# Edge stages of a graph network: index columns and carry rows brought by SyncE's DMA, attention in another order, roots by logarithm

### What does this kernel compute?

```python
def gt_layer(edge_index, embeds, qT, kT, vT, ln_s, ln_b):      # called twice
    rows, cols = (edge_index[0], edge_index[1])                # 25,000 edges, 50,000 nodes
    q = (embeds[rows] @ qT).reshape(-1, HEAD, hd)              # 8 heads of 16
    k = (embeds[cols] @ kT).reshape(-1, HEAD, hd)
    v = (embeds[cols] @ vT).reshape(-1, HEAD, hd)
    expAtt = jnp.exp(jnp.clip(jnp.einsum('ehd,ehd->eh', q, k), -10.0, 10.0))
    att = expAtt / (segment_sum(expAtt, rows)[rows] + 1e-08)
    out = segment_sum((att[..., None] * v).reshape(-1, d), rows) + embeds
    return (out - mu) / jnp.sqrt(var + 1e-06) * ln_s + ln_b

x = x + _L0_gnn_ref(relu(layernorm(x)), ...)                   # projection, two gt_layers, projection
# _L1_gnn_ref(relu(layernorm(x)), ...):
H = l2_normalize_rows(x)
z_local = segment_sum((H @ W_gcn)[src] * norm[:, None], dst) + b_gcn    # with a loop edge for each node
z_global = beta / n * (H @ (H.T @ H) @ W_V)
x = x + l2_normalize_rows(relu(z_local + z_global))
```

### What was edited?

In all three edge stages the integer lists lie in one tile (`c["lists"]`, by group: key, other end, target), and SyncE copies a group's columns from it into `idx` and `fidx` by DMA, three groups ahead; GpSimd waits for that load instead of copying. The row of `cm` is computed once for all edges when the lists are unpacked, stored to DRAM (`FROMROW`) and loaded a group at a time into partition 127; VectorE no longer builds `cm`. In the attention stages 1/sqrt(v) becomes exp(-0.5 ln v) on ScalarE with one activation table loaded at the start; VectorE's reciprocals for it go. The order within a step changes on VectorE, ScalarE and TensorE; in layer 2 the transposes of the normalised rows open TensorE's step, their copy `n2T` comes third on VectorE, and the block that finishes a row comes last there.

```diff
@@ unpack_lists @@
+            for l in range(2):
+                before = t["SORTED"][l * LIST + P - 1:l * LIST + P - 1 + EP, :].rearrange("(t c) k -> t c k", c=P)
+                sp.dma_start(lastT[1:HT, l, 0, :], before[0:HT - 1, 0, :]).then_inc(loaded, 16)
+                sp.dma_start(lastT[:, l, 1, :], before[HT - 1:NT - 1, 0, :]).then_inc(loaded, 16)
...
+                    o = dve.tensor_scalar(fromT[:, l, a, :], listT[:, 0, l, a, :], lastF[:, l, a:a + 1], None, ALU.is_equal)
@@ edge_attention, sync (edge_gcn alike) @@
+            def gather_list(g, m):
+                if exists(g):
+                    pace(sp, sp_passed, c_turned, g - 7)
+                    pace(sp, sp_passed, r_turned, g - 7)
+                    sp.dma_start(idx[:, m % 8, :, :], c["lists"][:, 0, bass.ds(g, 1), 0:2, :].rearrange("p o k e -> p (o k) e")
+                                 ).then_inc(idx_loaded[m % 8], 16)
+
+            def final_list(g, m):
...
+                    sp.dma_start(fidx[:, m % 8, :], c["lists"][:, 0, bass.ds(g, 1), 2, :].rearrange("p o e -> p (o e)")
+                                 ).then_inc(fidx_loaded[m % 8], 16)
+
             def step(s, m):
+                gather_list(s + 3, m + 3)
+                final_list(s + 3 - SC, m + 3 - SC)
                 if exists(s):
                     pace(sp, sp_passed, S_ready, s - 1)
                     sp.dma_start(keys[:, m % 2, :], t["KEYROW"][0, bass.ds(s * (ET * P), ET * P)].partition_broadcast(P)
                                  ).then_inc(keys_loaded[m % 2], 16)
+                    pace(sp, sp_passed, agg_mm, (s - 1) * ET)
+                    sp.dma_start(cm[P - 1:P, m % 2, :, :], t["FROMROW"][0, bass.ds(s * (ET * P), ET * P)].rearrange("(o j c) -> o j c", o=1, c=P)
+                                 ).then_inc(from_loaded[m % 2], 16)
@@ edge_attention, gpsimd (edge_gcn alike) @@
-                    pool.tensor_copy(fidx[:, mg % 4, :], c["finI"][:, 0, bass.ds(g * ET, ET)]).then_inc(fidx_ready, 1)
-                    pace(pool, pool_passed, fidx_ready, g + 1)
+                    pool.wait_ge(fidx_loaded[mg % 8], dma_count(g, mg % 8, 8))
+                    pool.sem_inc(pool_passed, 1)
...
-                    pool.tensor_copy(idx[:, m % 8, 0, :], c["keyI"][:, 0, bass.ds(s * ET, ET)])
-                    pool.tensor_copy(idx[:, m % 8, 1, :], c["otherI"][:, 0, bass.ds(s * ET, ET)]).then_inc(idx_ready, 1)
-                    pace(pool, pool_passed, idx_ready, s + 1)
+                    pool.wait_ge(idx_loaded[m % 8], dma_count(s, m % 8, 8))
+                    pool.sem_inc(pool_passed, 1)
@@ edge_attention, vector @@
-                    dve.reciprocal(rstd[:, before, :, :], std[:, before, :, :]).then_inc(rstd_ready, 1)
...
+                if last:
+                    g, mg = s - F, m - F
+                    if exists(g):
+                        need(dve, n2_turned, g + 1)
+                        need(dve, x2_mm, g)
+                        dve.tensor_copy(n2T[:, :, :], ps_r[:, :, :]).then_inc(n2T_ready, 1)
...
-                        dve.tensor_scalar(S[:, a2, j, :], kj, kc[:, a2, j + 1:j + 2], None, ALU.is_equal)
-                        o = dve.tensor_scalar(cm[QUAD:, a2, j, :], kj[QUAD:, :], kc[QUAD:, a2, j:j + 1],
-                                              c["e127"][QUAD:, :], ALU.is_equal, ALU.mult)
+                        o = dve.tensor_scalar(S[:, a2, j, :], keys[:, a2, j * P:(j + 1) * P], kc[:, a2, j:j + 1], None, ALU.is_equal)
@@ edge_attention, scalar @@
-                    nc.scalar.activation(std[:, par, 0, :], mv[:, par, 0, :, 1], ACT.Sqrt, bias=c["eps"][:, 1:2])
...
+                    o = nc.scalar.activation(std[:, par, 0, :], mv[:, par, 0, :, 1], ACT.Ln, bias=c["eps"][:, 1:2])
...
+                    nc.scalar.activation(rstd[:, m % 4, 0:kinds, :], std[:, par, 0:kinds, :], ACT.Exp, scale=-0.5).then_inc(rstd_ready, 1)
+            act.preload_act_table_set("natural_log_exp_and_others")
```

More of the change, by code:

```diff
@@ L118, in program @@
         c["fin"] = sb("fin", [P, 2, NT])
-        for name in ("keyI", "otherI", "finI"):
-            c[name] = sb(name, [P, 2, NT], I32)
+        c["lists"] = sb("lists", [P, 2, EG, 3, ET], I32)
         weights(nc, c, W_P_w, W_P_b, W_pos, q1, k1, v1, ln1_s, ln1_b, q2, k2, v2, ln2_s, ln2_b,
@@ L1113, in unpack_lists @@
         listT = sb("listT", [HT, 3, 2, 2, P])
+        lastT = sb("lastT", [HT, 2, 2, 2], I32)
+        lastF = sb("lastF", [HT, 2, 2])
+        fromT = sb("fromT", [HT, 2, 2, P])
         ends = sb("ends", [P, 2, NT])
@@ L1117, in unpack_lists @@
         loaded = sem("lists_loaded")
+        no_tile = sem("no_tile_before")
+        last_ready = sem("last_ready")
+        from_ready = sem("from_ready")
         floats = sem("list_floats")
@@ L1136, in _ @@
                 sp.dma_start(t["KEYROW"][l].rearrange("(a r c) -> r a c", a=2, c=P), listT[:, 0, l, :, :]).then_inc(stored, 16)
-            sp.wait_ge(stored, 32)
+            sp.wait_ge(from_ready, 1)
+            for l in range(2):
+                sp.dma_start(t["FROMROW"][l].rearrange("(a r c) -> r a c", a=2, c=P), fromT[:, l, :, :]).then_inc(stored, 16)
+            sp.wait_ge(stored, 64)
         @block.vector
         def _(dve):
-            dve.wait_ge(loaded, 64)
+            dve.memset(lastT[0:1, :, 0, :], -1).then_inc(no_tile, 1)
+            dve.wait_ge(loaded, 128)
+            for l in range(2):
+                dve.tensor_copy(lastF[:, l, :], lastT[:, l, :, l]).then_inc(last_ready, 1)
             for kind, tile, who in ((0, pairT, (0, 1)), (1, pairT, (1, 0)), (2, nextT, (0, 1))):
@@ L1144, in _ @@
                     dve.tensor_copy(listT[:, kind, l, :, :], tile[:, l, :, :, who[l]]).then_inc(floats, 1)
+            dve.wait_ge(last_ready, 2)
+            dve.wait_ge(floats, 2)
+            for l in range(2):
+                for a in range(2):
+                    o = dve.tensor_scalar(fromT[:, l, a, :], listT[:, 0, l, a, :], lastF[:, l, a:a + 1], None, ALU.is_equal)
+            o.then_inc(from_ready, 1)
             dve.wait_ge(ready, 3)
@@ L1186, in edge_attention @@
     last = layer == 2
+    kinds = 2 if last else 1
     UN, LO, HI = 8, 13, 45
@@ L1242, in edge_attention @@
             ss = sb("ss", [P, 2, ET])
+            over = sb("over", [P, ET])
             nrm = sb("nrm", [P, 2, ET])
@@ L1248, in edge_attention @@
             e1s = sb("e1_scaled", [P, 2, ET, D])
+        idx_loaded = [sem(f"idx_loaded{i}") for i in range(8)]
+        fidx_loaded = [sem(f"fidx_loaded{i}") for i in range(8)]
         r_loaded = [sem(f"r_loaded{i}") for i in range(8)]
@@ L1252, in edge_attention @@
         keys_loaded = [sem(f"keys_loaded{i}") for i in range(2)]
+        from_loaded = [sem(f"from_loaded{i}") for i in range(2)]
+        cm_cleared = sem("cm_cleared")
         new_stored = [sem(f"new_stored{i}") for i in range(4)]
-        names = ("sp_passed", "pool_passed", "dve_passed", "cleared", "idx_ready", "fidx_ready", "kc_ready",
+        names = ("sp_passed", "pool_passed", "dve_passed", "cleared", "kc_ready",
                  "S_ready", "dv_ready", "r_turned", "c_turned", "rT_ready", "cT_ready", "q_mm", "kv_mm", "q_ready",
@@ L1281, in step @@
                                  ).then_inc(keys_loaded[m % 2], 16)
-            run_steps(sp, step, EG, LO, HI, UN)
+                    pace(sp, sp_passed, agg_mm, (s - 1) * ET)
+                    sp.dma_start(cm[P - 1:P, m % 2, :, :], t["FROMROW"][0, bass.ds(s * (ET * P), ET * P)].rearrange("(o j c) -> o j c", o=1, c=P)
+                                 ).then_inc(from_loaded[m % 2], 16)
+            for g in range(3):
+                gather_list(g, g)
+            sp.wait_ge(cm_cleared, 1)
+            run_steps(sp, step, EG + SC - 3, LO, HI, UN)
         @block.gpsimd
@@ L1306, in step @@
                         pool.indirect_dma_start(t["X2" if last else "E1"][:, :],
-                                                bass.IndirectOffsetOnAxis(fidx[:, mg % 4, j:j + 1], 0), new, None,
+                                                bass.IndirectOffsetOnAxis(fidx[:, mg % 8, j:j + 1], 0), new, None,
                                                 bounds_check=bound, oob_is_err=False).then_inc(new_stored[mg % 4], 16)
@@ L1377, in step @@
                     dve.tensor_tensor(qk[:, :, :], qs[:, :, :], ps_kv[:, :, 0, :], ALU.mult).then_inc(qk_ready, 1)
+                if last:
+                    g, mg = s - F, m - F
+                    if exists(g):
+                        need(dve, n2_turned, g + 1)
+                        need(dve, x2_mm, g)
+                        dve.tensor_copy(n2T[:, :, :], ps_r[:, :, :]).then_inc(n2T_ready, 1)
+                if exists(ga):
+                    need(dve, qk_ready, ga + 1)
+                    need(dve, exp_ready, ga - 1)
+                    dve.tensor_reduce(att[:, a2, :], qk[:, :, :].rearrange("p j (h d) -> p (j h) d", h=HEADS),
+                                      AX_X, ALU.add).then_inc(att_ready, 1)
```

(134 more changed lines are left out.)

118 lines of the change are left out of this document (35 added, 83 removed).

### What did one profiled run look like?

The page is one execution under the profiler, slowest core; times in us unless marked ns, Lnnn a source line. Parts: engine busy times, 40 slices in busy tenths (PEclk is TensorE's granted clock), DMA queues, the critical chain, the costliest instruction groups (busy, mean ns, idle before and its releaser), DMA issues. The chain is left out here.

```text
span 5070.1 us, 81958 instructions
## 1 busy us (share of the span) xinstructions
PE 3950.2 (78%) x17865; PEld 3048.2 (60%) x17865; DVE 3723.9 (73%) x13592; ACT 2798.4 (55%) x7488; POOL 2683.5 (53%) x3830
## 2 busy tenths in 40 slices
PE   7886477777777677777748888788789997998897
PEld 2464366666666555555526666666667774766665
DVE  7996599999999565555537776776679995766665
ACT  0253477777777444333325554555479994545444
POOL 0177455555555577777755555665310006777776
PEclk9998799999999766555557776886799997988988
DMA  1132677777777433333323222332146663333332
GB/s 29 34 96 71 146 239 232 234 233 227 232 230 237 129 113 112 112 112 112 112 82 93 85 85 78 88 86 80 46 164 217 216 214 119 91 97 100 101 103 76
DMA packets 486495, 666.73 MB, mean 132 GB/s; under 512 B 89971, under 2 KB 348437, under 8 KB 486266
## 3 DMA queue, kind: packets, MB, share of 16 engines
q1 hardware_dynamic: 392186, 435.25, 28.0%
q0 software_dynamic: 94080, 229.20, 15.6%
HBM read 330.39 MB, written 355.85 MB: 135 GB/s over the span
## 5 line engine op out<-in xcount | busy, mean ns | idle before, releaser
L1291 POOL DMA_INDIRECT dst_rows<-embed,gather_idx x392 | 394.3, 1006 | 187.0 <-issue 106.8
L1291 POOL DMA_INDIRECT src_rows<-embed,gather_idx x392 | 384.6, 981 | 119.4 <-issue 119.4
L1096 PE MATMUL ps_x<-w2c,e1T 128*128 128x256 f32 (+1 forms) x782 | 219.9, 421 | 252.9 <-DVE x L930 252.5
L1498 ACT COPY carry<-ps_a 32x136 f32<-32x136 f32 x392 | 103.5, 264 | 548.5 <-PE ps_a L1589 541.4
L1059 PE MATMUL ps_hth<-r,rw 128*128 128x256 f32 x1564 | 372.4, 389 | 0.6 <-ACT rw L992 0.6
L1306 POOL DMA_INDIRECT x_rows<-x_new,final_idx x196 | 196.2, 1001 | 325.2 <-DVE x_new L1459 277.2
L1797 PE MATMUL n_ps_z<-n_wsum,n_hT 128*128 128x256 f32 x1564 | 359.2, 379 | 0.3 <-DVE n_hT L1718 0.3
L1587 PE MATMUL ps_a<-vals,same_src 128*128 128x136 f32 x784 | 251.5, 417 | 129.7 <-DVE avg L1367 68.5
L1059 PEld LDWEIGHTS ps_hth<-r,rw 128*128 128x128 f32 x1564 | 308.9, 198 | 47.5 <-ACT rw L992 1.4
L1096 PEld LDWEIGHTS ps_x<-w2c,e1T 128*128 128x128 f32 (+1 forms) x782 | 149.3, 205 | 296.0 <-issue 274.5
L1628 PE MATMUL ps_kv<-qkv,cT 128*128 128x256 f32 x784 | 268.5, 504 | 71.7 <-DVE x_new L1472 63.5
(11 more groups left out here) (254 smaller groups left out, 12598.5 us busy)
## 6 DMA issues: line engine op xcount, KB each, us to landing
embed<-xt SPq DMA_DIRECT2D x260, 396.0 KB, 4.3
embed<-e SPq DMA_DIRECT2D x260, 198.0 KB, 4.5
x_rows<-x SPq DMA_DIRECT2D x130, 396.0 KB, 4.5
n_x_in<-x_rows SPq DMA_DIRECT2D x130, 396.0 KB, 3.3
xt<-in_x_dram SPq DMA_DIRECT2D x130, 384.0 KB, 3.7
out_dram<-n_o_sb SPq DMA_DIRECT2D x130, 384.0 KB, 2.3
keys<-sorted_key_rows SPq DMA_DIRECT2D x98, 256.0 KB, 3.4
krow<-key_rows SPq DMA_DIRECT2D x49, 256.0 KB, 3.2
```

The source lines that it names most:

```text
L1096: o = pe.matmul(ps_x[0:p, j, :], e1T[:, mg % 2, j, 0:p], c["w2c"][:, :], start=True, stop=True)
L1291: pool.indirect_dma_start(tile[:, slot, j, :], None, source[:, :], bass.IndirectOffsetOnAxis(idx[:, islot, kind, j:j + 1], 0)).then_inc(lo ...
L1498: nc.scalar.copy(carry[QUAD:, j, :], ps_a[QUAD:, j, 0:VW]).then_inc(carry_ready, 1)
```

### How fast was the old version?

| what | value |
|---|---|
| time, median of 3 runs | 5077.81 us (5072.02 to 5106.26) |
| the profiled execution: its time, its span | 5071.82 us, 5070.1 us |
| busy share of the span: PE, DVE, ACT, POOL | 78%, 73%, 55%, 53% |
| groups in 600 us, attention layer 1 (from 1800 us on), by its scatters | 136 / 4 = 34 |
| groups in 600 us, attention layer 2 (from 2800 us on), by its scatters | 113 / 4 = 28 |
| groups in 600 us, edge stage of the convolution (from 4400 us on), by its scatters | 138 / 4 = 34.5 |

### Faster or slower?

Faster: a run takes 2.5% less time than it did.

The changed kernel takes 4971.99 us (median of 4 runs, 4948.85 to 4988.99) against 5092.03 us of the kernel before, measured beside it: a ratio on record of 0.9747, 95% interval 0.9714 to 0.9781 (the two medians alone give 0.9764). The profiled execution took 4969.32 us, its span is 4967.6 us. The forecast was 4778 us, 8 times in 10 between 4690 and 4900.

A forecast was written before the change was run, and what follows sets the result against it. GpSimd was taken to pace layer 1 and the convolution's edge stage, waits between GpSimd, VectorE and TensorE to cost layer 2. 85 + 65 + 160 - 10 = 300 us gave 4778 us, 8 times in 10 between 4690 and 4900.

The forecast's parts named there:

- Layer 1, forecast -85 us: Attention layer 1: index loads three groups ahead remove GpSimd's copies and the waits behind them, 1.7 us times 49 groups.
- The convolution's edge stage, forecast -65 us: Convolution's edge stage: GpSimd's copies and waits behind them go, but TensorE is close behind; 1.3 us a group.
- Layer 2, forecast -160 us: Attention layer 2: new order and VectorE's lighter load (no building of cm, no reciprocals) save 3.3 us a group.
- the new order puts those transposes first ... I take 3.3 us, 160 us in all: Layer 2: TensorE's transposes ahead of n2T, for which VectorE waits 4.3 us of a group's 21.4, come first.
- ScalarE's table loads: ScalarE's activation table loads go too, but ScalarE sets no pace, so no gain was counted.
- The other side: SyncE's added small DMAs slow GpSimd's indirect DMAs or land late: 440 us, ending about 5220 us; slower by over 1% 0.05.
- Unpacking and stage starts: Outside the edge stages' steady groups: longer unpacking and stage starts cost about 10 us, an estimate.
- its slower outcome: Whole kernel slower by over 1%, chance 0.05; the way named was SyncE's added small DMAs, about 5220 us.

### Why was the prediction right on two stages and wrong on the third?

**The main cause of the measured outcome.** The indices staged by SyncE are more than the whole gain: with GpSimd's copies put back alone the kernel took 5143.5 us, 171.5 us more than the changed one and 0.8% more than before. Attention layer 2, on the other side, became 84 us longer, because one block of VectorE, which finishes a row, stands in the wrong place of the new order: TensorE waits 2.6 us on the mean near the head of every step, and its granted clock falls behind that wait. With that block moved ahead of the sum x2 (the product from the transposes `n2T`, added to the rows) the kernel took 4620.6 us, 351 us less.

**Layer 1, forecast -85 us, measured -97 us: right.** The forecast was that GpSimd paces it, that its index copies and the waits behind them are 2.2 us of a group, and that loads three groups ahead save 1.7 of them. With the copies put back, 76 of the 97 us went, 1.6 us a group; the other 21 us belong to the rest of the change and were not taken apart further.

**The convolution's edge stage, forecast -65 us, measured -71 us: right**, for the same reason. With the copies put back the stage took 758.5 us: all of the gain went (754.5 us before). That TensorE is close behind GpSimd there shows too: its wait for the carry shrank from 59.6 us in 600 to 22.9 in 500.

**Layer 2, forecast -160 us, measured +84 us: wrong.** The step that failed is "the new order puts those transposes first ... I take 3.3 us, 160 us in all". It took VectorE's wait ahead of `n2T`, 4.3 us a group, for time to be won. But that was idle time of an engine that did not set the pace. TensorE was busy 497 of 600 us at a mean granted clock of 0.77, where the two levels are 1.2 and 2.4 GHz; that it sets the pace of the changed kernel is shown by the run with more work for it alone, below, and for the kernel before it is read off these rows. The wait ahead of `n2T` went as forecast, and VectorE waited for the product x2 instead, 256 us in 600. What counted was TensorE's own short wait, which the forecast did not look at: the block that finishes a row now stood between x2 and the next average, and TensorE waited 2.6 us for that average, against 1.2 us a group before (33.6 us in 28 groups). Behind it four products for the `hth` matrix mostly took 2.08 us instead of 1.13, in 93 of 104 cases against 45 of 111 before, and the mean clock fell to 0.68. It was not that TensorE waited more: all its waits in 600 us were 102 us before and 82 us after. They had come in three places of a step and now came nearly all in one. Nor was the idea of the new order wrong: with the block moved, layer 2 took 710.7 us, 249 less than before and 221 less than with the old order of the steps.

**That it is mostly the clock, and not the length of the wait,** is shown by the run in which TensorE did 20 needless transposes in that wait: more work, the average no earlier, and layer 2 took 774 instead of 1043.5 us at a granted clock of 0.93. That is 269 of the 333 us that moving the block won; the other 64 us may be the wait's own length and were not taken apart. The Trainium skill, in "TensorE: Matmul & The Clock Gate", section "What's actually happening", says that "the default state is throttled, and activity releases the throttle". The two runs agree with it (0.68 with the wait, 0.93 with work in it). The Trainium skill, on the same page, section "HAM oscillation — how this bites in real kernels", describes a loop that falls to the lower clock anew in each iteration because it waits for a DMA. The trace here shows that pattern behind a wait for VectorE, four transposes in 0.60 us ahead of the wait and slower products behind it, in 25 of the 26 steps.

**ScalarE's table loads.** The forecast put them at nothing. With the old order of the steps, but without the loads, layer 2 took 932 us, 27 us less than before, and that with less work on VectorE and GpSimd too; so they were worth little there. No run takes them out alone, and how much of layer 1's 21 us is theirs stays open. Each load took 1.28 us before, two a group. The Trainium skill, "ScalarE: Activation LUTs", section "What ACT_TABLE_LOAD costs", gives 1283 ns for the load. The trace has just that mean.

**The other side**, that the small loads would slow GpSimd's DMAs or land late, did not come: the gathers' mean in layer 1 went from 1055 and 1009 ns to 975 and 972, the scatters' from 1000 to 1077, so that the twelve of a group took 12.1 us against 12.3, and no DMA of the middle of a stage waited for a list. **Unpacking and stage starts**, forecast +10 us, came to about -18 us: the time to the first scatter of layer 1 fell by 6.6 us and the change from layer 1 to layer 2 by 12.2 us; no run shows why.

**The range** ended at 4900 us since the forecast took layer 2 as a gain in every case; its slower outcome was only thought of through the loads.

### What carries over to other kernels?

Before a wait is counted as a gain, ask whether its engine sets the pace; here a wait of VectorE of 120 us in 600 went and came back as one of 256 us at another place, while 1.8 us a group of work put in the wrong place cost 333 us. Where TensorE sets the pace and its granted clock is well under 1, look first for its own short waits that come back in every step: work that depends on nothing new belongs into the idle time of the engine that TensorE waits for, and not ahead of what TensorE waits for. On an engine that issues one indirect DMA after another, the small copies in between are dear, 1.6 us of waiting for 0.6 us of copying a group, and another queue can do them groups ahead.

### What did the runs show that was not expected?

Work that is thrown away made the kernel faster: 20 transposes a group in TensorE's wait, 2.2 us at the higher clock (2.78 us for 24 against 0.60 for 4), shortened layer 2 from 1043.5 to 774 us. In the changed kernel waits of 2.3 to 2.6 us, with one of 4.65 us every eight steps, go with slow `hth` products in 93 of 104 fours; with the block moved, where most waits are 0.42 us, 108 of the 122 fours counted took 1.13 us. Nor does the clock of the changed kernel recover for long: in six windows of 100 us from 2700 to 3300 us the granted clock stays between 0.65 and 0.74, while that of the kernel before wanders between 0.67 and 0.93 in the same stretch.
